# A four-layer graph network: a ring of five gather groups, sums added right behind the scores, wider attribute pieces

## What was changed

Three things. The attribute split takes pieces of 832 columns, through one raw buffer of its own in place of two, and both halves (high and low) of a piece go out in one store per 64 partitions; the stores of a chunk's two pieces come behind both pieces. The gathered rows have five group buffers instead of two, with one semaphore per group buffer. In the edge stage the addition of the first window follows the scores on VectorE, and ScalarE's copy of the other windows comes ahead of the one-hot scaling; the pick of the places moves behind the weights. The zeroing of the sums moves from the split scope at the start of the edge stage to the stage before it. The initial value of `messaged` rises from 2 to 5, and the waits on it on TensorE and ScalarE rise by 3, so that they wait for the same messages as before.

```diff
-SPLIT_COLS = 416
-SPLIT_PIECES = 32
+SPLIT_COLS = 832
+SPLIT_PIECES = 16
...
                 for r in range(2):
-                    for b in range(2):
-                        at = c * (4 * SPLIT_COLS) + (attr_split * SPLIT_PIECES + 2 * r + b) * SPLIT_COLS
-                        sp.dma_start(attr_raw[:, b, :], io["attr_t"][:, bass.ds(at, SPLIT_COLS)]).then_inc(attr_in[b], 16)
-                    for b in range(2):
-                        sp.wait_ge(attr_rest, c * 4 + 2 * r + b + 1)
-                        sp.sem_inc(tick, 1)
-                        at = c * (4 * SPLIT_COLS) + (attr_split * SPLIT_PIECES + 2 * r + b) * SPLIT_COLS
-                        for part, (of, done) in enumerate(((attr_high, high_stored), (attr_low, low_stored))):
-                            for half in range(2):
-                                sp.dma_start(
-                                    io["attr_parts"][part * ATTR:(part + 1) * ATTR,
-                                                     bass.ds(at + half * (EDGES_P // 2), SPLIT_COLS)],
-                                    of[half * ATTR:(half + 1) * ATTR, b, :]).then_inc(done[b], 16)
+                    at = c * (2 * SPLIT_COLS) + (attr_split * SPLIT_PIECES + r) * SPLIT_COLS
+                    sp.dma_start(attr_raw[:, :], io["attr_t"][:, bass.ds(at, SPLIT_COLS)]).then_inc(attr_in, 16)
+                    sp.wait_ge(attr_rest, c * 2 + r + 1)
+                    sp.sem_inc(tick, 1)
+                for r in range(2):
+                    at = c * (2 * SPLIT_COLS) + (attr_split * SPLIT_PIECES + r) * SPLIT_COLS
+                    for half in range(2):
+                        sp.dma_start(
+                            io["attr_parts"].rearrange("(a f) e -> f a e", a=2)[
+                                :, :, bass.ds(at + half * (EDGES_P // 2), SPLIT_COLS)],
+                            attr_parts[half * ATTR:(half + 1) * ATTR, r, :, :]).then_inc(attr_stored[r], 16)
...
+            nc.gpsimd.memset(keep["total"][:, :, :], 0.0).then_inc(cleared, 1)
...
-            kv = sc.sb("kv", [P, U, 2 * D])
+            kv = sc.sb("kv", [P, RING * G, 2 * D])
...
-                                kv[:, m % 2 * G + k, :], None, io["kv"],
+                                kv[:, step, :], None, io["kv"],
                                 bass.IndirectOffsetOnAxis(ap=src_now[:, turn, step:step + 1], axis=0),
-                                bounds_check=NODES_P - 1).then_inc(gathered[m % 2 * G + k], 16)
+                                bounds_check=NODES_P - 1).then_inc(gathered[first], 16)
...
                     gate(g, m)
+                    copy_later(g, m - 1, value)
                     mark(g, m)
                     if more:
-                        activate(g, m + 1, range(0, 1))
-                    copy_later(g, m - 1, value)
-                    if more:
-                        activate(g, m + 1, range(1, G))
+                        activate(g, m + 1, range(G))
...
+                    g = i * BODY
+                    turn, slot = divmod(m, RING)
+                    dve.wait_ge(gathered[slot], i * (BODY // RING * 16 * G) + (turn + 1) * (16 * G))
                     for b in range(2):
-                        two = slice(m % 2 * G + 2 * b, m % 2 * G + 2 * b + 2)
-                        for k in range(2):
-                            dve.wait_ge(gathered[m % 2 * G + 2 * b + k], g * 8 + m // 2 * 16 + 16)
...
-                    pair(g, m)
+                    pair(i, m)
                     score_steps(g, m)
-                    if picks_on:
-                        pick_places(g, m + 2)
+                    if value is not None:
+                        add(g, m - 1, value)
                     if more:
                         mark_spots(g, m + 1)
                     weigh(g, m)
-                    if value is not None:
-                        add(g, m - 1, value)
+                    if picks_on:
+                        pick_places(g, m + 2)
                     messages(g, m)
 
-                dve.sem_inc(messaged, 2)
+                dve.sem_inc(messaged, RING)
```

More of the change, by code:

```diff
@@ L717, in aggregate @@
         if attr_split is not None:
-            attr_raw = keep["tables"][:, 0:2 * SPLIT_COLS].rearrange("p (s e) -> p s e", s=2)
-            attr_high, attr_low = keep["attr_parts"][:, 0, :, :], keep["attr_parts"][:, 1, :, :]
-            attr_in, high_stored, low_stored = (sc.sems(n, 2) for n in ("attr_in", "high_stored", "low_stored"))
+            attr_raw, attr_parts = sc.sb("attr_raw", [P, SPLIT_COLS]), keep["attr_parts"]
+            attr_in, attr_stored = sc.sem("attr_in"), sc.sems("attr_stored", 2)
             attr_rounded, attr_rest = sc.sem("attr_rounded"), sc.sem("attr_rest")
@@ L810, in _ @@
             if attr_split is not None:
-                for b in range(2):
-                    sp.wait_ge(high_stored[b], 16 * SPLIT_PIECES + 1)
-                    sp.wait_ge(low_stored[b], 16 * SPLIT_PIECES + 1)
+                for r in range(2):
+                    sp.wait_ge(attr_stored[r], 16 * SPLIT_PIECES + 1)
         @block.vector
@@ L847, in _ @@
                         for r in range(2):
[L848 to L853, removed]
+                            dve.wait_ge(attr_rounded, j * 4 + par * 2 + r + 1)
+                            nc.vector.scalar_tensor_tensor(
+                                attr_parts[:, r, 1, :], attr_raw[:, :], keep["attr_scale"][:, 0:1],
+                                attr_parts[:, r, 0, :], ALU.mult, ALU.subtract).then_inc(attr_rest, 1)
                     dve.wait_ge(free, j * 2 + par + 1)
@@ L871, in _ @@
             if attr_split is not None:
-                for b in range(2):
-                    act.sem_inc(high_stored[b], 1)
-                    act.sem_inc(low_stored[b], 1)
+                for r in range(2):
+                    act.sem_inc(attr_stored[r], 1)
             with act.Fori(0, NODE_TILES // SLOTS) as i:
@@ L884, in _ @@
                         for r in range(2):
[L885 to L891, removed]
+                            act.wait_ge(attr_stored[r], j * 64 + par * 32 + 1)
+                            act.sem_inc(tick, 1)
+                            act.wait_ge(attr_in, j * 64 + (2 * par + r) * 16 + 16)
+                            act.sem_inc(tick, 1)
+                            nc.scalar.activation(attr_parts[:, r, 0, :], attr_raw[:, :], ACT.Identity,
+                                                 scale=keep["attr_scale"][:, 0:1]).then_inc(attr_rounded, 1)
                     act.wait_ge(free, j * 2 + par + 1)
@@ L1331, in attention_inputs @@
         loaded, stored = sc.sems("loaded", SLOTS), sc.sem("stored")
-        consts, normed, gained, shifted, turned, x_ready, multiplied, ready, tick = (
+        consts, normed, gained, shifted, turned, x_ready, multiplied, ready, tick, cleared = (
             sc.sem(n) for n in ("consts", "normed", "gained", "shifted", "turned", "x_ready", "multiplied", "ready",
-                                "tick"))
+                                "tick", "cleared"))
         block = sc.block()
@@ L1466, in attention_edges @@
         same = outer.sb("same", [P, GROUPS])
-        total = outer.sb("total", [P, NODE_TILES + G - 1, D])
+        total = keep["total"]
         q_parts = outer.sb("q_parts", [P, NODE_TILES, 2, D], F16)
@@ L1481, in attention_edges @@
             w_scale = sc.sb("w_scale", [P, 2])
-            high_done, low_done, loaded, weights, cleared, own_sem = (
-                sc.sem(n) for n in ("high_done", "low_done", "loaded", "weights", "cleared", "own"))
+            high_done, low_done, loaded, weights, own_sem = (
+                sc.sem(n) for n in ("high_done", "low_done", "loaded", "weights", "own"))
             scale = PowerScale(sc, w_scale[:, :], sc.ps("peak_ps", [P, 512]))
@@ L1505, in _ @@
                                          scale=keep["q_scale"][:, 0:1]).then_inc(high_done, 1)
-            @block.gpsimd
-            def _(pool):
-                nc.gpsimd.memset(total[:, :, :], 0.0).then_inc(cleared, 1)
             @block.tensor
@@ L1567, in attention_edges @@
             ps_m = sc.ps("ps_m", [P, G, D])
-            gathered, attr_in, dst_in = sc.sems("gathered", U), sc.sems("attr_in", RING), sc.sems("dst_in", 2)
+            gathered, attr_in, dst_in = sc.sems("gathered", RING), sc.sems("attr_in", RING), sc.sems("dst_in", 2)
             (set_up, sources, spot_hots, hots, multiplied, q_picked, picks, activated, paired, scored, gated,
@@ L1706, in scatter @@
                     pe.sem_inc(tick, 1)
-                    pe.wait_ge(messaged, g + m + 3)
+                    pe.wait_ge(messaged, g + m + 6)
                     pe.sem_inc(tick, 1)
@@ L1738, in activate @@
                     for k in tiles:
-                        act.wait_ge(messaged, g + m + 1)
+                        act.wait_ge(messaged, g + m + 4)
                         act.sem_inc(tick, 1)
@@ L1811, in mark_spots, with pair @@
```

(33 more changed lines are left out.)

## The computation

```python
q = x_norm @ Wq.T + bq
k = x_norm @ Wk.T + bk
v = x_norm @ Wv.T + bv
dk = jax.nn.silu(edge_attr @ Wdk.T + bdk)      # edge_attr: 53125 x 64
dv = jax.nn.silu(edge_attr @ Wdv.T + bdv)
attn = jnp.sum(q[dst] * k[src] * dk, axis=1)
attn = jax.nn.silu(attn) * _cosine_cutoff(edge_weight)
msg = v[src] * dv * attn[:, None]
agg = jax.ops.segment_sum(msg, dst, num_segments=x.shape[0])
out = agg @ Wo.T + bo
return x + out
```

## Baseline

| what | value |
|---|---|
| median of 3 runs | 2507.91 us (2503.16 to 2515.87) |
| profiled execution | 2510.66 us, span 2509.1 us |
| PE / PEld busy | 1823.4 us (73%) / 1107.9 us (44%) |
| DVE busy | 1334.4 us (53%) |
| ACT busy | 841.7 us (34%) |
| POOL busy | 569.6 us (23%) |
| DMA | 326.78 MB, mean 130 GB/s |

### One profiled run, no edit

The page is one execution under the profiler, slowest core; times in us unless marked ns, Lnnn a source line. Parts: engine busy times, 40 slices in busy tenths (PEclk is TensorE's granted clock), DMA queues, the critical chain, the costliest instruction groups (busy, mean ns, idle before and its releaser), DMA issues. The chain is left out here.

```text
span 2509.1 us, 46498 instructions
## 1 busy us (share of the span) xinstructions
PE 1823.4 (73%) x9499; PEld 1107.9 (44%) x9500; DVE 1334.4 (53%) x3236; ACT 841.7 (34%) x1595; POOL 569.6 (23%) x572
## 2 busy tenths in 40 slices
PE   4666666976973467859949388887888788855985
PEld 2444443544541333435525245444444454533543
DVE  8777664326111621014768567777777677745006
ACT  1255552001110021102311266666666666622000
POOL 1000000100000100000011365666666666610001
PEclk7666668988996787879979799999999999977997
DMA  2000005975334432232223366766666666665714
GB/s 78 4 0 0 0 0 156 301 222 154 88 94 115 136 91 71 82 107 86 84 76 115 107 185 182 190 187 184 187 183 184 181 186 187 180 221 183 233 44 145
DMA packets 289794, 326.78 MB, mean 130 GB/s; under 512 B 87465, under 2 KB 252219, under 8 KB 289725
## 3 DMA queue, kind: packets, MB, share of 16 engines
q1 hardware_dynamic: 245901, 174.24, 24.2%
q0 software_dynamic: 43840, 151.94, 20.3%
HBM read 251.69 MB, written 74.37 MB: 130 GB/s over the span
## 5 line engine op out<-in xcount | busy, mean ns | idle before, releaser
L1665 POOL DMA_INDIRECT edge_kv<-kv,edge_src_now x440 | 475.0, 1079 | 282.2 <-DVE edge_message L1840 153.5
L916 PE MATMUL agg_sums<-first_adj,agg_parts 128*128 x2400 | 439.1, 348 | 77.5 <-DVE agg_parts L835 58.5
L916 PEld LDWEIGHTS agg_sums<-first_adj,agg_parts 128*128 128x128 f16 x2400 | 241.9, 102 | 279.6 <-issue 123.6
L1743 ACT ACTIVATE edge_d_kv<-edge_ps_d,edges_d_scale 128x512 f32<-128x512 f32 x440 | 275.1, 681 | 4.0 <-PE edge_ps_d L1683 3.7
L1820 DVE TENSOR_TENSOR edge_prod<-edge_ps_q,edge_kv 128x512 f32<-128x512 f32 x220 | 150.8, 689 | 188.6 <-DMA edge_kv<-kv,edge_src_now 140.9
L1715 PE MATMUL edge_ps_m<-edge_message,edge_hot 128*128 128x256 f32 x880 | 239.3, 418 | 6.3
L641 ACT ACTIVATE first_adj<-build_part 128x1200 f32 x136 | 159.1, 1170 | 119.8 <-PE build_part L674 98.1
L1681 PE MATMUL edge_ps_d<-edges_w_high,edge_attr 128*128 128x512 f16 x440 | 172.1, 391 | 16.6 <-issue 10.5
L1715 PEld LDWEIGHTS edge_ps_m<-edge_message,edge_hot 128*128 128x128 f32 x880 | 160.6, 202 | 46.0 <-issue 7.4
L851 DVE SCALAR_TENSOR_TENSOR first_tables<-first_tables,all_attr_scale 128x416 f16<-128x416 f32 x64 | 39.0, 648 | 264.0 <-ACT first_tables L890 264.0
L1682 PE MATMUL edge_ps_d<-edges_w_low,edge_attr 128*128 128x512 f16 x440 | 171.4, 390 | 0.0
(11 more groups left out here) (316 smaller groups left out, 2443.9 us busy)
## 6 DMA issues: line engine op xcount, KB each, us to landing
adj_copy<-first_adj SPq DMA_DIRECT2D x8, 2500.0 KB, 14.0
second_adj<-adj_copy SPq DMA_DIRECT2D x6, 2500.0 KB, 10.1
edge_dst_all<-dst_place SPq DMA_DIRECT2D x110, 128.0 KB
edge_attr<-attr_parts SPq DMA_DIRECT2D x440, 32.0 KB
first_tables<-attr_t POOLq DMA_DIRECT2D x32, 416.0 KB, 5.1
first_tables<-attr_t SPq DMA_DIRECT2D x64, 208.0 KB, 2.5
attr_parts<-first_tables SPq DMA_DIRECT2D x256, 52.0 KB, 1.9
agg_t<-agg_staged SPq DMA_DIRECT2D x64, 200.0 KB, 1.9
```

Of the source, the lines that this page charges most:

```text
L916: last = nc.tensor.matmul(ps[:, par, h, 0:CHUNK], parts[:, s, part, h * P:(h + 1) * P], adj[:, s, bass.ds((j * 2 + par) * CHUNK, CHUNK)], ...
L1665: nc.gpsimd.indirect_dma_start(kv[:, m % 2 * G + k, :], None, io["kv"], bass.IndirectOffsetOnAxis(ap=src_now[:, turn, step:step + 1], axis=0),
L1743: nc.scalar.activation(d_kv[:, m % 2 * G + k, :], ps_d[:, k, :], ACT.Silu, scale=d_scale[:, 0:1]).then_inc(activated, 1)
```

## A guess before measuring

Two waits, for gathered rows and for ScalarE's copy, were taken to bound the edge stage. Savings of 95, 25, perhaps 8 and at most 2 us summed to 130 us, or 2378 us, raised to 2388 us; range 2335 to 2450 us.

## On the chip

New time over old: 0.9192, so faster.

The kernel after takes 2303.57 us (median of 4 runs, 2302.64 to 2312.6) against 2507.26 us before, a ratio of 0.9192 with a 95% interval of 0.9158 to 0.9225. That is 204 us less; the forecast was 120 us less, with 2335 us as its lower end.

A forecast was written before the change was run, and what follows sets the result against it.

The forecast's parts named there:

- the attribute split: Second and third products: fewer stores and wider pieces save 25 us in the third and perhaps 8 us in the second.
- the moved zeroing: Zeroing of the sums, moved to the stage before: worth 2 us at most.
- the edge stage: Edge stage: from 7.06 to 6.2 us a group, 0.86 us saved, 95 us over 110 groups.
- the 10 us added at the end for the tight cycle: Edge stage, tight on four engines: the summed 2378 us was raised to 2388 us.
- the gather wait: Edge stage: VectorE waits 108.1 us in 85 groups for gathered rows, 1.27 us a group; five group buffers remove it.
- one of the floors: Edge stage: GpSimd needs 467.4 us in 85 groups, 5.5 us a group, for busy time, issue and index copy.
- half a microsecond for hand-overs: Edge stage: with several chains near 5.7 us a group, hand-overs were expected to leave 6.2 us.
- TensorE's wait for ScalarE's copy: Edge stage, before the scatter: 90.3 us in 85 groups, 1.06 us a group; the earlier addition and copy shorten it.
- the feared cost of the copy ahead of the one-hot scaling: Edge stage: scatter waits for one-hots; 0.3 us more a group, with 1 us a chunk, gives 2550 us; slower had 0.03.
- the estimate of the split itself: Third product, SyncE's queue: 19 us a chunk becomes 15 us, from two passes of 6.2 us and four stores.
- perhaps 8 us: Second product: gains less from the new attribute split than the third product's 25 us, perhaps 8 us.

The follow-up runs named there:

- the split alone: The kernel before with only the attribute split changed, to 832-column pieces and joint stores: 2442.79 us against 2506.66 us, ratio 0.9745.
- order alone: The kernel before with only the addition right behind the scores and the copy ahead of the one-hot scaling, two gather buffers: 2494.11 us, ratio 0.9955.
- the ring alone: The kernel before with only five gather buffers, the order of VectorE and ScalarE left as it was: 2400.28 us, ratio 0.9578.

## Review

### Why the forecast named the right side and fell short

The forecast was 2388 us, 2335 to 2450 us; 2303.57 us were measured. It was right that both places gain and which waits go, and wrong on the size of both. The change came out 84 us larger than forecast, and the terms of the sum miss it as follows: the attribute split by about 49 us (84.3 us up to the edge stage, with the moved zeroing, where 35 us were forecast), the edge stage by 24 us (119.4 instead of 95 us), and the 10 us added at the end for the tight cycle, which no run bore out. Most of the gain is the edge stage, most of the miss is the split.

**Main cause: the edge stage.** It gave 119.4 us of the 208.0 us between the traces. With two gather buffers GpSimd could gather for a group only when the messages of the group two back were made, and VectorE then waited for the rows. With five buffers alone the kernel took 2400.28 us instead of 2506.66 us, 106 us less, and the edge stage 667.2 us instead of 777.2 us, so the buffers account for 110.0 of the 119.4 us; with the new order of VectorE and ScalarE alone it took 2494.11 us, 13 us less. The forecast said 95 us, from 7.06 to 6.2 us a group; measured over the 110 groups it is 7.07 to 5.98 us.

- Named rightly: the gather wait as the cost, and GpSimd as one of the floors (5.5 us a group by its busy time, issue gaps and index copies).
- The step that failed: from floors near 5.7 us it set 6.2 us, with half a microsecond for hand-overs (the time between one engine's end and the next one's start), which no row bore out. GpSimd's gathers, once free, follow each other with little between but the 0.3 us gaps of issue: its rows after fill 520.4 of 520 us, 5.93 us a group. With five buffers the hand-overs of the others are hidden. GpSimd's own pace slowed from the 5.5 us that the forecast counted to 5.9 us: a gather took 1115 ns instead of 1083 ns, the issue gaps grew from 0.25 to 0.29 us a gather, and the index copies and the waits left, 0.07 and 0.08 us a group, had not been counted. Why gathers take longer when they follow each other closely is open; that the transfers of the rows hold them up was not tested. One memset of 0.54 us more on GpSimd in each group made the kernel 34 us longer, 0.31 us a group, so its pace is close to what sets the end of the stage.
- TensorE's wait for ScalarE's copy (90.3 us in 85 groups) was read as a second bound. With five buffers alone, the copy in its old place, it fell to 14.6 us in 82 groups; with the copy moved alone it turned into waits for messages. Most of it was the echo of late gathers, and the feared cost of the copy ahead of the one-hot scaling did not come.

**Second cause: the attribute split.** It gave about 79 us ahead of the edge stage (the split alone starts the edge stage 79.0 us earlier); the forecast said 33 us.

- For the third product the estimate of the split itself came out: 19 to 15 us a chunk, measured 19.6 to 14.7 us. In part that was luck, as one piece, loaded and worked on, was put at 6.2 us with parts that add up to 5.4 us (3, 1.2 and 1.2) and took 5.7 us. The chunk fell by more, from 28.1 to 22.1 us, since what follows the split in the queue, the counts, their matmuls and the stores, fell by another 1.0 us, the time by which the four matmuls on the counts got shorter (651 ns each instead of 902 ns). The forecast said 25 us for the product, from 3 to 4 us in each of 8 chunks, and 38.9 us were measured between its first and last chunk.
- The step that failed most was the second product, "perhaps 8 us", for which the forecast gives no working. It gained 29.4 us between its chunks, 21 us more; in the third product the miss is 14 us. A chunk needed 22.7 us of SyncE's queue there and 18.6 us now, and the whole difference comes through. The queue, and not TensorE, ends this product: TensorE is done with the sums at 736 us and the last chunk is staged at 754.8 us. TensorE's wait for staging, 19.0 us before and none after, shows only part of this. Its matmuls also took 140.2 us before and 131.1 us after; its granted clock was 0.91 to 0.96 in stretches in which it stood still in between and is 1.00 now, when it is busy without a break; that part stands in no wait row.
- The stretches up to the first chunk of each product got 6.0 and 6.3 us shorter, and with the split alone 3.4 and 7.0 us, so that they go with the split; the forecast had no term for them.
- That issues in the queue cost time was shown by taking the joint stores apart again: 2331.67 us, 28 us more, with 5.1 instead of 3.0 us of stores a chunk.

**A cost that nobody put there.** The split alone made the untouched edge stage 16.6 us longer. VectorE shows gaps of 3 to 4 us at each turn of the loop of ten groups, and the instruction queue moves 76 packets instead of 33, 57 of them in the edge stage where there were 11. The kernel after has the same 76 packets, and gaps of 3.4 to 5.4 us. There, shifting VectorE's code by 24 idle instructions brought the packets to 31 and the gaps to none, with the same work; the split alone was not run shifted. The Trainium skill (Runtime: NRT & Kernel Launch, Instruction fetch mechanics) says that an engine's instruction memory holds two blocks of 16 KiB and that a taken branch to a target outside them waits for a fetch; the 43 packets more and the gaps at the loop's turns, which came and went with the place of the code, agree with that rule. How many blocks this loop touches, no run here shows. In the kernel after, this cost is nearly hidden: with the code shifted the kernel took 2296.97 us, 6.6 us less, as VectorE then waited 48.4 us for GpSimd's gathers instead.

**The parts and the whole.** Split, ring and order alone gave 63.9, 106.4 and 12.6 us, together 182.9 us; all together gave 203.7 us. The 17 us that the edge stage loses with the split alone are most of the difference, if five buffers hide the code gaps that stand there; this is argued from the rows. The moved zeroing was not run by itself: the stretch between the third product and the edge stage took 307.7 to 311.4 us in the four kernels that have it and 311.7 to 312.6 us in the four that don't.

**The last step.** The terms of the forecast summed to 2378 us, and 10 us were added "since the edge cycle is tight on four engines". Here the tight engines, with buffers between them, ran close to the pace of the slowest.

### What to carry to other kernels

When a wait is a ring through buffers, cost the change by the sum of everything that the slowest engine in it does (busy, issue gaps, its small copies), and expect the others' hand-overs to be hidden once there are buffers to run ahead, as they were here; other waits seen beside it may be its echo. When a queue of DMA issues does per-chunk work behind a double-buffered product, compare its period from load to load with the product's, and not TensorE's recorded wait: here about half or more of the issue time saved came through, and merging stores paid although a merged issue is a little longer. After any change in an unrolled program, look at the packets of the instruction queue and at gaps on issue at the turns of loops: a stage can get slower that was not edited.

### What the runs showed of the hardware that was not expected

- A gather of 128 rows of 2 KB took GpSimd 1083 ns when it often waited between gathers (before), 1115 ns after, and 1150 to 1173 ns with the code shifted and with the ring alone, where it hardly waited (1.2 and 0.3 us in all). The median stayed between 1012 and 1054 ns, and the long ones grew in number: of 440 gathers 46 took over 1.2 us before, 69 after, 70 with the code shifted and 136 with the ring alone.
- A store of both halves through one issue held SyncE's queue for 0.76 us, one of a single half for 0.64 us.
- The same loop on VectorE, at another place in the code, had gaps of 3.40 to 5.35 us at each of its nine turns (in the kernel after), and none with 24 idle instructions ahead of it.
- TensorE's granted clock in the second product was 0.91 and 0.96 of full speed (between its two levels of 1.2 and 2.4 GHz, on average over a stretch) in stretches with idle time of 6 to 9 us in 40, and 1.00 where it had none.
